# A state space layer with routed experts: the readout sum of a state step three steps later, and four buffers for the scans

## The edit

TensorE adds the readout of step n - 3 in its step n (LAG 3); the readouts left over at the end of the 64 steps are added in steps 63 and 64. The ring of scans hs gets four buffers (KEPT); the rings of dA and hC stay at three. The silu product of a batch comes in VectorE's step 3 of the next batch, ahead of that step's scan, where it was in step 2 between inject and scan.

```diff
-    LAG = 2
+    LAG = 3
     AHEAD = 3
+    KEPT = 4
...
-        hs_room = sb("hs_room", [P, AHEAD, NC, L])
+        hs_room = sb("hs_room", [P, KEPT, NC, L])
         hC_room = sb("hC_room", [P, AHEAD, NC, L])
-        hs = [hs_room[:, i] for i in range(AHEAD)]
+        hs = [hs_room[:, i] for i in range(KEPT)]
...
                 if LAG <= n < B * NS:
                     sum_state(n - LAG)
+                if n == B * NS - 1:
+                    sum_state(n - LAG + 1)
                 if n + 1 < B * NS and by_token(n):
                     spread_B(n + 1)
                 if n == B * NS:
-                    for i in range(n - LAG, n):
+                    for i in range(n - LAG + 1, n):
                         sum_state(i)
...
             def scan(n, halves=range(NC)):
-                if n >= AHEAD:
-                    dve.wait_ge(S["hC_ok"], NC * (n - AHEAD + 1))
+                if n >= KEPT:
+                    dve.wait_ge(S["hC_ok"], NC * (n - KEPT + 1))
...
-                    dve.tensor_tensor_scan(hs[n % AHEAD][:, c, :], dA[n % AHEAD][:, c, :], dBu_bank(n, c)[:, :], 0.0,
+                    dve.tensor_tensor_scan(hs[n % KEPT][:, c, :], dA[n % AHEAD][:, c, :], dBu_bank(n, c)[:, :], 0.0,
...
                 if not by_token(n):
                     inject(n)
-                    if NS < n and n % NS == LAG:
-                        tail_yz(n // NS - 1)
+                if NS < n and n % NS == LAG:
+                    tail_yz(n // NS - 1)
+                if not by_token(n):
                     while done < n and n < B * NS - 1:
...
-                    pool.tensor_tensor(hC[n % AHEAD][:, c, :], hs[n % AHEAD][:, c, :],
+                    pool.tensor_tensor(hC[n % AHEAD][:, c, :], hs[n % KEPT][:, c, :],
```

More of the change, by code:

```diff
@@ L1290, in last_readout @@
                 dve.wait_ge(Cb_in[n // PAIR % RING], 16 * (n // PAIR // RING + 1))
-                dve.tensor_tensor(hC[n % AHEAD][:, 1, :], hs[n % AHEAD][:, 1, :], Cb[n // PAIR % RING][:, n % PAIR, :],
+                dve.tensor_tensor(hC[n % AHEAD][:, 1, :], hs[n % KEPT][:, 1, :], Cb[n // PAIR % RING][:, n % PAIR, :],
                                   ALU.mult).then_inc(S["last_ok"], 1)
```

## The computation

```python
def selective_scan(u, dt, A, Bm, Cm, D):
    dA = exp(dt[..., None] * A)
    dBu = (dt * u)[..., None] * Bm[:, :, None, :]
    h = scan over tokens of (h = dA * h + dBu)
    y = einsum('blds,bls->bld', h, Cm)
    return y + u * D

y = selective_scan(xc, dt, A, Bm, Cm, D) * silu(z)
x = x + (h_in + y @ out_proj_w.T)            # x, h_in: after layer norms
out = x + gate * expert[argmax](layernorm(x))  # relu MLP, 128 -> 512 -> 128
```

## The kernel as it stood

| | |
|---|---|
| time, median of 3 runs | 404.07 us (403.51 to 409.55) |
| profiled execution | 404.11 us, its span 402.3 us |
| granted TensorE clock, mean | 0.865 |
| TensorE matmul busy | 301.4 us, 75% of the span |
| VectorE busy | 308.1 us, 77% |
| ScalarE busy | 264.5 us, 66% |
| GpSimd busy | 254.5 us, 63% |

### Its profile

How to read it: one execution, slowest core, us unless ns; L and a number is a source line. 1 busy time by engine, 2 the same in 40 slices (tenths; PEclk the granted TensorE clock), 3 DMA queues, 4 the chain that set the end, 5 groups by cost and what they waited for, 6 DMA issues and landing times. The chain is left out here.

```text
span 402.3 us, 6625 instructions
## 1 busy us (share of the span) xinstructions
PE 301.4 (75%) x1890; PEld 239.5 (60%) x1890; DVE 308.1 (77%) x629; ACT 264.5 (66%) x557; POOL 254.5 (63%) x231
## 2 busy tenths in 40 slices
PE   7853986637599686558975644669989899888991
PEld 5412565436467455446754434458889799877991
DVE  7449999867987999999789995855698996561321
ACT  3478467786756979545696973519998756554660
POOL 6036675977564475976644859987166677667642
PEclk9985798977989975866999856579999999998996
DMA  6949531112112013021111110094333253344310
GB/s 167 342 114 261 125 103 59 55 52 78 52 65 95 4 53 106 0 104 53 54 52 55 55 66 14 28 281 182 117 129 107 74 161 112 104 140 160 140 65 0
DMA packets 30254, 40.06 MB, mean 100 GB/s; under 512 B 3444, under 2 KB 19690, under 8 KB 30219
## 3 DMA queue, kind: packets, MB, share of 16 engines
q1 hardware_dynamic: 27243, 36.89, 28.8%
q0 software_dynamic: 1904, 2.35, 2.1%
q10 hardware_dynamic: 1072, 0.40, 0.4%
HBM read 25.03 MB, written 6.14 MB: 77 GB/s over the span
## 5 line engine op out<-in xcount | busy, mean ns | idle before, releaser
L1552 POOL TENSOR_TENSOR hC_room<-hs_room,Cb 128x512 f32<-128x512 f32 x127 | 158.3, 1274 | 82.6 <-DVE hs_room L1282 80.7
L1282 DVE TENSOR_TENSOR_SCAN hs_room<-dA,psX 128x512 f32<-128x512 f32 x108 | 126.3, 1202 | 2.2 <-PE psX L689 1.9
L696 PE MATMUL psY<-ident,hC_room 128*128 128x128 f32 x512 | 80.0, 309 | 9.1 <-POOL hC_room L1552 9.1
L696 PEld LDWEIGHTS psY<-ident,hC_room 128*128 128x128 f32 x512 | 70.3, 161 | 15.8 <-POOL hC_room L1552 11.3
L1012 ACT ACTIVATE dA<-room,Aneg 128x512 f32<-128x512 f32 x64 | 42.6, 714 | 24.0 <-DVE hs_room L1282 19.9
L1012 ACT ACTIVATE dA<-dt,Aneg 128x512 f32<-128x512 f32 x64 | 42.5, 719 | 12.3 <-DVE hs_room L1282 8.7
L660 PE MATMUL psB<-parts,pick 96*128 96x512 bf16 x44 | 20.4, 464 | 25.8 <-DVE psX L1269 18.3
L1269 DVE TENSOR_TENSOR psX<-room,psB 128x512 f32<-128x512 f32 x50 | 31.8, 678 | 8.4 <-PE psB L660 8.3
L1070 ACT ACTIVATE hh<-psU,w1s 128x128 f32<-128x128 f32 x104 | 29.7, 371 | 12.8 <-PE psU L802 12.7
L1269 DVE TENSOR_TENSOR psX<-dtu,psB 128x512 f32<-128x512 f32 x38 | 24.3, 685 | 13.8 <-PE psB L660 13.7
L1037 ACT ACTIVATE dBuT<-dtuT,BT 128x256 f32<-128x256 f32 x80 | 33.9, 495 | 0.3 <-PE psX L689 0.3
(11 more groups left out here) (262 smaller groups left out, 587.7 us busy)
## 6 DMA issues: line engine op xcount, KB each, us to landing
Cb<-c_rows SPq DMA_DIRECT2D x32, 512.0 KB, 3.8
w1s<-w_raw SPq DMA_DIRECT2D x37, 259.0 KB, 2.6
w_raw<-in_L_ffn_w_dram SPq DMA_DIRECT2D x16, 256.0 KB, 5.9
x_tiles<-xe SPq DMA_DIRECT2D x7, 264.0 KB, 7.8
room<-x_tiles SPq DMA_DIRECT2D x5, 264.0 KB, 4.4
xt<-in_L_attn_x_dram SPq DMA_DIRECT2D x3, 256.0 KB, 4.3
x_tiles<-xe SPq DMA_DIRECT2D x3, 198.0 KB, 8.0
hs_room<-x_tiles SPq DMA_DIRECT2D x2, 264.0 KB, 3.4
```

The costliest lines, as they stand in the source:

```text
L696: t = pe.matmul(psY[:, j, c * P:(c + 1) * P], src[:, c, j * P:(j + 1) * P], ident[:, :], start=first and j % 2 == 0 and c == 0, stop=True, ...
L1282: dve.tensor_tensor_scan(hs[n % AHEAD][:, c, :], dA[n % AHEAD][:, c, :], dBu_bank(n, c)[:, :], 0.0, ALU.mult, ALU.add).then_inc(S["h_ok"], 1)
L1552: pool.tensor_tensor(hC[n % AHEAD][:, c, :], hs[n % AHEAD][:, c, :], Cb[n // PAIR % RING][:, n % PAIR, :], ALU.mult).then_inc(S["hC_ok"], 1)
```

## Timing with the edit

Run time went up by 1.5%.

The changed kernel took 411.33 us as a median (410.72 to 415.14 over 4 runs), the kernel before 404.78 us along with it: a ratio of 1.0154, 95% interval 1.0092 to 1.0217. The profiled execution took 410.93 us, its span 409.2 us. The change made the kernel slower by about 6 us. Medians are over all runs, while every ratio compares only the runs within 1.5% of the fastest of their kernel, which is why a ratio can be smaller than that of the medians.

What follows compares the result with a forecast made beforehand. Until 271 us the loop of VectorE, TensorE and GpSimd sets the state steps, then the TensorE stream sets most of the chain; -0.2 + about 1.2 = +1 us gives 405.1 us, range 400.5 to 409.0.

Steps and rivals of the forecast that it cites:

- the 2% that had the largest chance: Whole kernel: a time within 2% of the kernel before, chance 0.88; faster by over 2% 0.04, slower by over 2% 0.08.
- each readout now needs the sum of its own step: GpSimd's readouts: three hC buffers tie each to its own step's sum; GpSimd mostly has room, no time added.
- What the change removes: Border to the last batch: TensorE's readout waits and VectorE's 3.3 us silu wait go, but only 0.2 us is gained.
- TensorE's three waits for readouts: Border to the last batch: 9.1 us in all vanish, but the inject also needs dtu, so 0.2 us is gained.
- the silu product a step later: Last border: VectorE about 2.3 us ahead at 268 us, a lead lost behind the first expert's weights.
- What the change adds to the last batch: First sum and skip term move behind the expert-weight stop: two groups of 0.87 us, 1.7 us less gaps.
- the term of 1.2 us: Last batch's first sum with skip term in a full TensorE stream: 1.7 us, about 1.2 after gaps.
- The way to a slower end that was named: First batch: readouts behind TensorE's five stops for expert weight copies (12.8 us) hold up dtu, some 8.5 us more, 412.6 us.

## Looking back

### Why the prediction was wrong

The forecast was 405.1 us with a range of 400.5 to 409.0; 411.33 us lies above it. The ratio, 1.0154, is within the 2% that had the largest chance, but its interval reaches to 1.0217.

**The step that failed** was the sentence that each readout now needs the sum of its own step, as the hC buffers stay three, but that GpSimd mostly has room: the forecast put this term at nothing, and it cost most of the loss. The first half was right: the readouts came to wait 43.6 us for TensorE's sums. GpSimd did have room: it was busy for 255.5 us of 409.2. But a readout that starts later runs beside other VectorE operations, and some of these stand until the readout ends. That is the main cause of the loss. The same 629 VectorE instructions took 312.4 us where they took 308.1, and nearly all of it lies in six of them: 0.16 to 1.19 us, 0.28 to 1.13, 0.29 to 1.12, 0.23 to 0.94, 1.22 to 1.73 and 0.17 to 0.53. Undone alone, by a fourth hC buffer in the changed kernel (in another series of runs), the ratio to the kernel before fell from 1.0154 to 1.0026 and VectorE's busy time to 307.3 us; put alone into the kernel before, by a ring of two hC buffers, it brought the ratio to 1.0067 and VectorE to 314.3 us. From step 2 to step 49 the scans fell 4.8 us behind in the changed kernel, 6.3 with the ring of two, and not at all (0.4 us ahead) with the ring of four. Of the changed kernel's 4.8 us, 3.7 came at the five steps in which those six operations lie: 0.98 at step 12, 0.39 at 14, 0.82 at 24, 0.63 at 28 and 0.84 at 40; with the ring of four the same steps lost nothing.

How one operation is held up is seen best where a large one, of 1024 columns, meets the readouts (timeline of the changed kernel from 79 to 84 us: start us, us, engine, line, operation, out<-in):

```profile
80.45 3.48 POOL L1556 TENSOR_TENSOR hC_room<-hs_room,Cb 128x512 f32<-128x512 f32 x2 [1.67 <-PE psY L697]
81.06 1.73 DVE L1239 SCALAR_TENSOR_TENSOR room<-room 128x1024 f32<-128x1024 f32 x1 [1.07 <-ACT room L997]
```

Two readout halves that take 2.50 us elsewhere took 3.48, and the VectorE operation 1.73 where it took 1.22: each waited for the other. VectorE's scans and its products with PSUM, which lie over readouts all the time, keep their 1.2 and 0.68 us. So it is not GpSimd's being busy, but its meeting with certain operations. The five small ones end 0.02 to 0.03 us after the readout beside them (95.85 us behind 95.82, 97.07 behind 97.05, 139.94 behind 139.92, 161.54 behind 161.51, 215.87 behind 215.85). The Trainium skill, in "SBUF — State Buffer", section "Who interferes with whom", states this in a rule: "A DVE instruction with two SBUF inputs contends with a GpSimd instruction that reads SBUF", and adds that the order of issue decides who blocks. The trace agrees for four of the six, which have two inputs in SBUF, while a scan or an inject, which was not held, has one in PSUM. The other two are scalar operations on one tile and were held all the same (0.17 to 0.53 us, 0.23 to 0.94). That a shared port is the reason was not tried by itself; that the late readouts cause the longer operations is shown by the ring of four and the ring of two.

**What the change removes** came out as forecast, but for the silu products. The forecast said that TensorE's three waits for readouts (9.1 us) would vanish and give nearly nothing, as dtu holds the next inject too: the inject was then released by dtu, with 5.12 us of idle time before it where it had 5.45. It said that the silu product a step later would put VectorE ahead for a moment and that the lead would be lost at the expert weights: at step 50 the scans ended 0.3 us ahead of the kernel before although step 49 was 4.5 us behind, and at step 51 they were 5.6 us behind. But moving the silu product did not end VectorE's standing ahead of it. At the last border VectorE stood 4.6 us where it had stood 3.3, and at the two earlier ones, where it had not stood, 1.6 and 0.8 us. The first of these is the timeline row

```profile
117.08 1.29 DVE L1303 TENSOR_TENSOR yz<-psY,zs 128x512 f32<-128x512 f32 x2 [1.61 <-PE psY L697]
```

and the scans lost 1.1 us around it, from step 17 to step 20, with TensorE's granted clock at 0.72 from 110 to 120 us. In another execution of the same program up to step 49 VectorE stood 0.5 us there and nothing was lost, so this piece varies between executions. Around the second border the changed kernel regained 0.6 us.

**What the change adds to the last batch was right in kind and too small.** The batch's first sum and its skip term now stand behind the stop for the first expert's weights. The forecast took two groups of 0.87 us, less what gaps take, about 1.2 us. They took 1.92 and 1.54 us, at a granted clock of 0.66 from 275 to 280 us, where the kernel before had 1.00; TensorE had stood 2.3 us just before the first expert's matmuls. In the 4 us from the start of these matmuls the clock was 0.60 in the changed kernel and 0.50 with a fourth hC buffer, but 1.00 in both runs that moved the sums back ahead of the stop (with three hC buffers and with four), so part of the price is the clock. From step 49 to 63 the changed kernel lost 1.8 us, and 0.5 us with the sums moved back; with a fourth hC buffer it lost 3.1 us, and 0.7 us with the sums moved back as well. So the move cost 1.3 us in one pair of traces and 2.4 in the other: the term of 1.2 us was too small by up to a factor of two.

**The way to a slower end that was named** (readouts held behind the stops for expert weights of the first batch, which hold up dtu, 412.6 us) came near the time by another road; the 8.5 us that it added were not worked out from any row. In the changed kernel dtu of the second batch did start 3.9 us later (97.0 against 93.1 us), but the scans of its first step ended only 1.4 us later than in the kernel before, of which 1.0 us had come at step 12, where the VectorE operation of 1024 columns was held, and 0.4 at step 14, where two small ones were.

**The sum as it turned out:** 4.8 us in the loop and 1.8 us in the last batch, in a span that grew by 6.9 us. With a fourth hC buffer and the late sums moved back, both at once, the ratio is 1.0008 (0.9959 to 1.0056), so the two together account for the loss. The times show the first of them; that the second adds its part is seen in the traces alone, as 1.0026 and 1.0008 lie within each other's intervals. The lower mean granted clock of the changed kernel's profiled execution (0.842 against 0.865) does not explain the loss: a run of the changed kernel at 0.866 still took 410.72 us, where the kernel before took 404.11 at 0.865.

The fourth scan buffer, by itself in the kernel before, changed nothing (ratio 0.9995), as the scans had not stood for a free one: in the kernel before VectorE stood 1.9 us ahead of them for TensorE, and never for a readout. Whether the changed kernel needs that buffer was not tried.

### What to carry to other kernels

When a consumer is moved k steps later, every ring between it and its producers needs k more buffers, or the producer is tied to the consumer's own step; here hs was widened and hC, which the moved sum reads, was not, and the readouts came to wait 43.6 us. An engine that has room is not free to run at any time: look at what runs on its neighbours where its work would land, operation by operation. The trace of the kernel before already showed the price, in one and the same operation of 4 columns (timeline of VectorE):

```profile
95.71 0.16 DVE L1188 SCALAR_TENSOR_TENSOR vv<-vv,mv 128x4 f32<-128x4 f32 x1
...
167.62 1.18 DVE L1188 SCALAR_TENSOR_TENSOR vv<-vv,mv 128x4 f32<-128x4 f32 x1
```

The first had no readout beside it, and the second ended 0.02 us after a readout. And for each matmul moved later, look whether a stop for data lies between its old place and its new one.

### What was not expected of the hardware

- A product of 8 columns on VectorE took 0.17 us where GpSimd did nothing (15.86 us in the kernel before), 0.29 us where it met the end of a GpSimd product of 512 columns, and 1.12 us where it met nearly all of one, while scans of 512 columns beside the same GpSimd work kept their 1.20 us.
- The granted clock of TensorE in one and the same stretch (70 to 80 us), with the same program up to there, was 0.74 in one execution and 0.50 in another, and with the fourth hC buffer 1.00 and 0.50. At the half clock one step ended 3.5 us later, so a single profile can hide or feign a difference of that size; comparing the end of every state step between two traces tells where it came in.
